# Last group's v units moved into the state stage, GpSimd additions in smaller pieces, and reordered turns, in a one-core language-model tower

**Profiler page.** How to read it: one execution, slowest core, us unless ns; L and a number is a source line. 1 busy time by engine, 2 the same in 40 slices (tenths; PEclk the granted TensorE clock), 3 DMA queues, 4 the chain that set the end, 5 groups by cost and what they waited for, 6 DMA issues and landing times.

```text
span 433.4 us, 8419 instructions
## 1 busy us (share of the span) xinstructions
PE 402.3 (93%) x2895; PEld 354.6 (82%) x2895; DVE 276.6 (64%) x609; ACT 243.7 (56%) x438; POOL 209.6 (48%) x234
## 2 busy tenths in 40 slices
PE   2979899899998988998999999999999999998996
PEld 2978788788678866887988888888898898897885
DVE  6866998889756688964654654654655555555333
ACT  4677878778886346633535536536436436435442
POOL 6776988821009176567346346336436445433000
PEclk9998999999999899998999999999999999999999
DMA  4351121299958981101301301301301301100101
GB/s 113 114 177 56 54 63 53 70 298 305 301 159 239 241 322 52 51 0 50 99 0 50 97 2 48 97 0 48 97 1 48 97 0 49 48 0 0 50 0 50
DMA packets 32924, 39.01 MB, mean 90 GB/s; under 512 B 3477, under 2 KB 29171, under 8 KB 32768
## 3 DMA queue, kind: packets, MB, share of 16 engines
q1 hardware_dynamic: 29760, 33.12, 24.8%
q0 software_dynamic: 3136, 5.52, 4.4%
HBM read 34.69 MB, written 8.65 MB: 100 GB/s over the span
## 4 chain that ended last, share of the span: by engine, by line
PE 52%; DVE 6%; ACT 2%; issue 0%; DVEq 0%; ACTq 0%
PE ps L1205 17%; PE ps L1206 17%; PE ps L1207 17%; DVE hid_lo L1142 3%; PE ps L1327 1%; DVE act_out L1136 1%; DVE sw_lo L1087 1%; ACT act_out L893 1%; DVE h2n L1030 1%; DVE h2nT_lo L1129 1%; ACT hid_hi L906 0%; DVE o_sb L1157 0%; ACT act_out L897 0%; ACT h2nT_hi L887 0%; DVEq L72 0%
## 5 line engine op out<-in xcount | busy, mean ns | idle before, releaser
L1142 DVE SCALAR_TENSOR_TENSOR hid_lo<-act_out,hid_hi 128x512 fp32r<-128x512 f32 x64 | 56.8, 889 | 55.9 <-ACT hid_hi L906 55.9
L893 ACT ACTIVATE act_out<-ps,vec 128x512 f32<-128x512 f32 x32 | 22.1, 689 | 89.5 <-PE ps L1207 89.5
L1136 DVE SCALAR_TENSOR_TENSOR act_out<-ps,vec,act_out 128x512 f32<-128x512 f32 x32 | 24.0, 750 | 52.3 <-ACT act_out L893 52.3
L715 POOL TENSOR_TENSOR h_sb<-h_sb,bias_e 128x256 f32<-128x256 f32 x32 | 24.9, 781 | 53.6 <-DVE h2n L1030 53.6
L1205 PE MATMUL ps<-h2nT_hi,sw_hi 128*128 128x512 f32 x128 | 50.1, 391 | 0.5 <-DVE sw_lo L1087 0.5
L1207 PE MATMUL ps<-h2nT_hi,sw_lo 128*128 128x512 f32 x128 | 50.0, 391 | 0.0
L1206 PE MATMUL ps<-h2nT_lo,sw_hi 128*128 128x512 f32 x128 | 50.0, 391 | 0.0
L708 POOL TENSOR_TENSOR zc_lo<-v_sb,zc_hi 128x256 fp32r<-128x256 f32 x32 | 29.4, 921 | 35.7 <-ACT zc_hi L883 35.7
L897 ACT ACTIVATE act_out<-ps,vec 128x512 f32<-128x512 f32 x32 | 22.1, 689 | 39.7 <-PE ps L1207 39.4
L575 POOL DMA_INDIRECT cat<-table_dram,x_ids x32 | 35.9, 1123 | 8.5 <-issue 5.9
L906 ACT ACTIVATE hid_hi<-act_out 128x512 fp32r<-128x512 f32 x64 | 39.7, 622 | 0.0
(11 more groups left out here) (136 smaller groups left out, 1262.9 us busy)
## 6 DMA issues: line engine op xcount, KB each, us to landing
toep_l<-kernel_rows_dram SPq DMA_DIRECT2D x14, 512.0 KB, 7.4
toep_r<-kernel_rows_dram SPq DMA_DIRECT2D x12, 512.0 KB, 7.7
h_rows_dram<-h_ring SPq DMA_DIRECT2D x32, 128.0 KB, 1.8
h_in<-h_rows_dram SPq DMA_DIRECT2D x8, 512.0 KB, 4.5
stage<-w_e_dram POOLq DMA_DIRECT2D x7, 512.0 KB, 3.7
out_dram<-o_sb SPq DMA_DIRECT2D x7, 512.0 KB, 3.2
bias_e<-rows_dram SPq DMA_DIRECT2D x1, 1024.0 KB
toep_r<-kernel_rows_dram SPq DMA_DIRECT2D x4, 256.0 KB, 6.2
```

What stands on the lines that cost most here:

```text
L715: nc.gpsimd.tensor_tensor(at, at, bias_e[:, bass.ds(e, 1), :].rearrange("p o c -> p (o c)"), ALU.add).then_inc(h2_biased, 1)
L893: nc.scalar.activation(act_out[:, n % 4, :], ps[bank][:, :], ACT.Silu, bias=vec[:, C_SB1 + j:C_SB1 + j + 1]).then_inc(act_done, 1)
L1136: nc.vector.scalar_tensor_tensor(act_out[:, n % 4, :], ps[bank + 1][:, :], vec[:, C_SB3 + j:C_SB3 + j + 1], act_out[:, n % 4, :], ALU.add, ...
L1142: nc.vector.scalar_tensor_tensor(hid_lo[:, n % 4, :], act_out[:, n % 4, :], 0.5 if kind == SHARED else 0.25, f32(hid_hi[:, n % 4, :]), ALU ...
```

**Old kernel.**

| | before |
|---|---|
| device time, median of 3 (lowest to highest) | 433.99 us (433.41 to 436.34) |
| profiled execution: its own time | 435.05 us |
| profiled execution: span | 433.4 us |
| busy PE / DVE / ACT / POOL | 402.3 / 276.6 / 243.7 / 209.6 us |
| mean granted PE clock | 0.988 |
| DMA moved | 39.01 MB |

**Reference program.**

```python
h = embed(x) * 16                                   # four tables, width 384 when laid side by side
n = layernorm(h)
x1 = n @ w1.T + w1_b
x_conv = silu(depthwise_conv3(x1))                  # along the sequence of 128
# scan over the 32 rows of the batch dimension is along axis 1 (128 steps), 16 states per channel:
#   s = s * sigmoid(A) + x_t * B ; y_t = sum(s * C) + D * x_t
v = silu(n @ v1.T + v1_b)
h = h + (ssm(x_conv) * v) @ w2.T + w2_b
n = layernorm(h)
shared = silu(n @ sw1 + sb1) * (n @ sw3 + sb3) @ sw2 + sb2
out = 0.5 * sum over the token's two experts of gelu(n @ w1[e] + b1[e]) @ w2[e] + b2[e]
return h + (shared + out) / 2
```

**Modification.** In the last group the projection order becomes x1 units (0, 2, 1, 3), then v units (0, 2, 1, 3). Its v units at places 6 and 7 are projected on PE after chunks 3 and 7 of the state stage, and evacuated on ACT there; its x turns 2 and 3 come after chunk 0, turn 3 in the bank of the h turns. The state stage then waits for 14 x parts. The projection weights move in SBUF, so that they outlive phase A; y_sb is split by halves. In phase A the x turns of step 6 stand ahead of the h turns, and in group 1 the low part of h pair 2 follows its turn directly instead of standing behind the next step's embedding work. On POOL the w2 bias is added in four pieces of 128x256 (before: one of 128x1024), spread over the slot, and the expert's low part is made in two pieces. In the last slot ACT makes the high part of unit 6 ahead of activation 7.

```diff
+LAST_PROJ = [(X1, 0), (X1, 2), (X1, 1), (X1, 3), (V, 0), (V, 2), (V, 1), (V, 3)]
+LATE_V = {3: 6, 7: 7}
...
-            if first and r == 6 or second and r in (0, 2):
-                out_.append(("hn_lo", 0, 0 if first else 1 + r // 2))
+            if first and r == 6 or second and r == 0:
+                out_.append(("hn_lo", 0, 0 if first else 1))
...
-                if pair == 3:
-                    out_.append(("hn_lo", 0, 3))
-            elif not first and r in (4, 6):
+                if pair >= 2:
+                    out_.append(("hn_lo", 0, pair))
+            if r == 6 and not (isinstance(i, int) and i == GROUPS):
+                behind("x", r, 3, True)
+            if not first and r in (4, 6):
                 add("hn", 0, (r - 4) // 2)
                 add("hn_lo", 0, (r - 4) // 2)
...
-            behind("x", r, 3, X1_AT)
-            behind("silu", r, 2, X1_AT)
+            x_behind = isinstance(i, int) and i == GROUPS and r >= 6
+            if not x_behind and r != 6:
+                behind("x", r, 3, True)
+            behind("silu", r, 2, True)
             add("mm", 2, 5 + r) if r < 3 else add("mm", 1, r - 3)
+            if x_behind:
+                behind("x", r, 3, True)
...
             toep_load(q)
-            if q == TRING:
+            if q == NQ - 1:
                 sp.wait_ge(mm_done, 8 * GROUPS)
                 sp.dma_start(first_row[:, :, :], ...
...
-            nc.gpsimd.tensor_tensor(ex_lo[to][:, :, :], stage[:, 2 * par:2 * par + 2, :], f32(ex_hi[to][:, :, :]),
-                                    ALU.subtract).then_inc(ex_done, 1)
+            for k in range(2):
+                last = nc.gpsimd.tensor_tensor(ex_lo[to][:, k, :], stage[:, 2 * par + k, :], f32(ex_hi[to][:, k, :]),
+                                               ALU.subtract)
+            last.then_inc(ex_done, 1)
...
         def mixer_1():
 
             mixer_lo(1, 0)
+            for g in range(GROUPS):
+                add_w2_bias(1, 1, g)
             mixer_lo(1, 1)
...
             mixer_lo(1, 3)
-            for g in range(2, GROUPS):
-                power_step(GROUPS + g, g, eps2_done, rstd2_done)
-                mixer_bias(0, 0, g - 1)
-            mixer_bias(0, 0, GROUPS - 1)
-            add_w2_bias(0, 2)
+            add_w2_bias(0, 2, 0)
+            mixer_bias(0, 0, 1)
+            add_w2_bias(0, 2, 1)
+            power_step(GROUPS + 2, 2, eps2_done, rstd2_done)
+            mixer_bias(0, 0, 2)
+            add_w2_bias(0, 2, 2)
+            mixer_bias(0, 0, 3)
+            power_step(GROUPS + 3, 3, eps2_done, rstd2_done)
+            add_w2_bias(0, 2, 3)
...
-                if g == GROUPS - 1 and times is not None:
-                    add_w2_bias(1 - par, times)
                 mixer_bias(e, par, g)
                 if g + 2 < GROUPS:
                     mixer_lo(e, g + 2)
+                if times is not None and g >= 2:
+                    add_w2_bias(1 - par, times, 2 * g - 4)
+                    add_w2_bias(1 - par, times, 2 * g - 3)
...
-        def add_w2_bias(par, times, row=w2_bias):
+        def add_w2_bias(par, times, g, row=w2_bias):
...
-            at = h_in[:, par, :, :]
-            nc.gpsimd.tensor_tensor(at, at, row[:, :, :].broadcast_to([P, GROUPS, D]), ALU.add).then_inc(h_biased, 1)
+            at = h_in[:, par, g, :]
+            nc.gpsimd.tensor_tensor(at, at, row[:, 0, :], ALU.add).then_inc(h_biased, 1)
...
-        add_w2_bias(1, 1)
         slot(0, 0, 2)
...
-                if n or before:
+                last_slot = isinstance(e, int) and e == RES - 1
+                if (n or before) and not (last_slot and n == UNITS - 1):
                     hidden_hi(*((e, n - 1) if n else (e - 1, UNITS - 1)))
+                if last_slot and n == UNITS - 2:
+                    hidden_hi(e, n)
...
-        pe.wait_ge(x_lo_done, 15)
+        pe.wait_ge(x_lo_done, 14)
...
             if q == 0:
+                x_turn(GROUPS - 1, 2, last_one=True)
                 x_turn(GROUPS - 1, 3, last_one=True)
+            if q in LATE_V:
+                project(GROUPS - 1, LATE_V[q], late=True)
             if q == NQ // 2 - 1:
                 pe.wait_ge(x_lo_done, 16)
             if q >= NQ // 2:
                 if q == NQ // 2:
                     pe.wait_ge(y_done, NQ)
+                if q == NQ // 2 + 2:
+                    pe.wait_ge(mm_evac, 8 * GROUPS)
                 y_turn(q - NQ // 2)
```

More of the change, by code:

```diff
@@ L63, with is_last, projection, x1_at @@
 X1_AT = [PROJ.index((X1, g)) for g in range(4)]
+LAST_PROJ = [(X1, 0), (X1, 2), (X1, 1), (X1, 3), (V, 0), (V, 2), (V, 1), (V, 3)]
+LATE_V = {3: 6, 7: 7}
+def is_last(i):
+    return isinstance(i, int) and i == GROUPS - 1
+def projection(i, at):
+    return (LAST_PROJ if is_last(i) else PROJ)[at]
+def x1_at(i, n):
+    return n if is_last(i) else X1_AT[n]
+def x1_part(i, n):
+    g = projection(i, x1_at(i, n))[1]
+    return g // 2, g % 2
 def slot_of(r):
@@ L126, in _tower @@
     hnT = sb(mem_a, "hnT", [P, 2, 2, HALVES, GTOK], F32R, L)
+    wv_hi = sb(mem_a, "wv_hi", [P, 2, HALVES, D], F32R, L)
+    wv_lo = sb(mem_a, "wv_lo", [P, 2, HALVES, D], F32R, L)
     hnT_hi, hnT_lo = hnT[:, :, 0, :, :], hnT[:, :, 1, :, :]
@@ L130, in _tower @@
     x_sil = sb(mem_a, "x_sil", [P, 4, 4, SEQ], F32, L)
-    wv_hi = sb(mem_a, "wv_hi", [P, 2, HALVES, D], F32R, L)
-    wv_lo = sb(mem_a, "wv_lo", [P, 2, HALVES, D], F32R, L)
     x_ids = sb(mem_a, "x_ids", [P, GROUPS, RES], I32, L)
@@ L157, in _tower @@
     mem_y = ExitStack()
-    y_sb = sb(mem_y, "y_sb", [P, BATCH, D], F32, L)
+    y_sb = sb(mem_y, "y_sb", [P, HALVES, BATCH, P], F32, L)
     mem_y.close()
@@ L287, in add, with behind @@
                 out_.append((name, i - back if back else i, index))
-        def behind(name, r, lag, positions=range(RES)):
-            at = (r - 3 - lag) % RES
+        def behind(name, r, lag, x1=False):
+            at, back = (r - 3 - lag) % RES, 1 if r >= 3 + lag else 2
+            group = i - back if isinstance(i, int) else None
+            positions = [x1_at(group, n) for n in range(4)] if x1 else range(RES)
             if at in positions:
-                add(name, 1 if r >= 3 + lag else 2, positions.index(at))
+                add(name, back, positions.index(at))
         first = isinstance(i, int) and i == 0
@@ L319, in phase_a @@
                 add("shift", back, pair + 1)
-            behind("conv_left", r, 1, X1_AT)
+            behind("conv_left", r, 1, True)
             if r % 2 == 0:
                 add("eps", 0, r - 2) if r else add("eps", 1, RES - 2)
-            behind("conv_right", r, 1, X1_AT)
+            behind("conv_right", r, 1, True)
             if first and r in (5, 7) or second and r in (1, 2):
@@ L377, in hnT_at, with turn_bank, x_bank, x_at @@
         return v[:, :, :, 2 * pair:2 * pair + 2]
[L379 to L383, removed]
+    def turn_bank(i, n):
+        return HNP if is_last(i) and n == 3 else XP
+    def x_bank(i, n):
+        return turn_bank(i, n)[:, :].rearrange("u (b c) -> u c b", b=4)
+    def x_at(t, i, n):
+        k, half = x1_part(i, n)
         return t[:, half * P:(half + 1) * P, bass.ds(8 * i + 4 * k, 4)]
@@ L395, in y_at @@
     def y_at(q, bank):
-        first = q * CH + bank * CH // 2
-        return y_sb[:, :, first:first + CH // 2]
+        first = q % (NQ // 2) * CH + bank * CH // 2
+        return y_sb[:, 1 - q // (NQ // 2), :, first:first + CH // 2]
     def yt_bank(u):
@@ L748, in mixer @@
                     mixer_lo(e, g + 2)
-        def add_w2_bias(par, times, row=w2_bias):
-            need(pool, h_back[par], 16 * times, half_set)
-            at = h_in[:, par, :, :]
-            nc.gpsimd.tensor_tensor(at, at, row[:, :, :].broadcast_to([P, GROUPS, D]), ALU.add).then_inc(h_biased, 1)
+                if times is not None and g >= 2:
+                    add_w2_bias(1 - par, times, 2 * g - 4)
+                    add_w2_bias(1 - par, times, 2 * g - 3)
+        def add_w2_bias(par, times, g, row=w2_bias):
+            if g == 0:
+                need(pool, h_back[par], 16 * times, half_set)
+            at = h_in[:, par, g, :]
+            nc.gpsimd.tensor_tensor(at, at, row[:, 0, :], ALU.add).then_inc(h_biased, 1)
         def slot(e, par, times, load=True, bias=True):
@@ L767, in _ @@
         pool.wait_ge(first_row_in, 16)
-        add_w2_bias(0, 1, first_row)
-        pool.wait_ge(h_biased, 1)
+        for g in range(GROUPS):
+            add_w2_bias(0, 1, g, first_row)
+        pool.wait_ge(h_biased, GROUPS)
         piece_lo(1)
@@ L837, in x_hi_part, with out_ @@
         def x_hi_part(i, u, last_one=False):
-            if isinstance(i, int) and i == GROUPS - 1 and u == 3 and not last_one:
+            if is_last(i) and u >= 2 and not last_one:
                 return
             need(act, x_turned, 4 * i + u + 1)
-            nc.scalar.copy(x_at(x_hi, i, u), x_bank()).then_inc(x_hi_done, 1)
-        def out_(i, at):
-            kind, g = PROJ[at]
```

(53 more changed lines are left out.)

**Forecast.** The prediction took PE to bound the end of phase A and fill the slots after 210 us; 3 us (state stage), 2 us (group 1) and 3 us (first slot) sum to 8 us, from 434 to 426 us, range 422 to 430 us.

**Outcome.** The edit saved 2.6% of the run time.

| | before | after |
|---|---|---|
| device time, median of 6 (lowest to highest) | 434.51 us (433.41 to 436.34) | 423.34 us (423.06 to 424.86) |
| ratio after to before, 95% interval | | 0.9744 (0.9715 to 0.9772) |
| span of the profiled execution | 433.4 us | 421.4 us |
| mean granted PE clock | 0.988 | 0.996 |

The kernel is 11.2 us faster; the two profiled spans differ by 12.0 us. The page of the kernel after: instruction totals, then the group of DVE low parts of the hidden units (count, busy time, mean of one in ns; idle before).

The account below looks back on a forecast made before the run.

Parts of the forecast that it names:

- the three places: End of phase A with the state stage, 3 us; group 1, 2 us; the first slot, 3 us: together 8 us.
- A long GpSimd addition holds up a DVE operation in the first slot; pieces free 3 us: First slot: a 2.37 us DVE low part under POOL's 2.40 us addition makes PE wait 1.98 us; quarter pieces gain 3 us.
- The slots after 210 us are full of PE work, which no part of the change shortens: Expert slots after 210 us: PE has work throughout, so no gain was counted there.
- The last slot's high part counts as nothing: Last slot: making the high part of unit 6 ahead of activation 7 was counted as no gain.
- DVE makes a low part late in group 1; freeing it is worth 2 us: Group 1: PE stands still 2.57 us before an h turn, behind embedding work on DVE; the new order gains 2 us.
- Two v units leave the end of phase A, cost little inside the state stage, and its end moves with its start: 3 us: End of phase A: two units of about 1.45 us move into PE's waits for matrices; the state stage ends 3 us earlier.
- The x turns in step 6 count as nothing: Phase A, step 6: putting the x turns ahead of the h turns was counted as no gain.

**Why the prediction was right, and where it fell short.**

The main cause of the outcome is GpSimd's smaller and better placed operations, which no longer hold up DVE low parts that PE waits for. With the bias additions and the expert's low part whole again, the kernel took 429.2 us instead of 423.3; by the ratios to the kernel before this is 5.7 of a gain of 11.1 us. In that run the eight expert slots were 5.67 us longer than with the change. The slots are one pass each through the experts for an eighth of the tokens. In the two traces of the change, 12.04 us apart, the rest is 2.54 us from phase A, 2.36 from there to the first slot, and 0.85 behind the last activation.

- *The predicted time, 426 us, was 2.7 us too long, and the measured 423.3 us lies in the range of 422 to 430.* The direction was right; the gain was forecast as 8 us and measured as 11.2. By the two traces the three places that the sum counted gave 8.0 us: phase A 2.54, the state stage 2.36, the first slot 3.06. What the sum left out are 4.1 us, in two steps that it set to nothing, and they carry the time well below 426 us.
- *"A long GpSimd addition holds up a DVE operation in the first slot; pieces free 3 us": right.* The traces show 3.06 us up to the second activation of slot 1. With whole additions put back, DVE's low part took 2.37 us again (0.70 with the change), PE waited 1.97 us for the turn, and the granted clock was 0.62 in the window behind it. The prediction took the low part to end just as the addition ends; it ended 0.55 us later, at 196.38 against 195.84 us. The clock's part is not fixed: with additions and low part whole, PE waited 1.96 us in the same place and the clock stayed at 1.00, and by the last activation of that slot 1.77 us were lost instead of the 3.23 of the kernel before.
- *"The slots after 210 us are full of PE work, which no part of the change shortens": wrong, and the largest miss.* From the second activation of slot 1 to the first of slot 7 the kernel gained 3.23 us (2.15 in slots 1 to 5, 1.08 in slot 6). The slices of nine tenths hid waits of 0.2 to 0.4 us, one in each of slots 1 to 5. The wait of 1.16 us in slot 6 was not hidden: the page of the kernel before shows eight tenths in its 37th slice, 390.0 to 400.9 us, and not nine in every slice from 210 us on (two slices of phase A, from 43 and from 76 us, have eight tenths as well), and its groups name what PE waited for. With whole additions the five losses returned one by one, 0.35 to 0.49 us; with the whole low part the 1.1 us of slot 6 returned. That group, from the page of the kernel before:

```profile
L1205 PE MATMUL ps<-sw_hi,hid_hi 128*128 128x256 f32 x128 | 38.0, 297 | 1.2 <-DVE hid_lo L1142 1.2
```

- *"The last slot's high part counts as nothing": wrong by 0.85 us.* The lead grows by that much from the last activation to the last matmul: 4.84 us before, 3.99 with the change. The profile of before had shown 0.60 us of PE waiting there for a low part. The stretch is 3.99 us in all eight traces that make the high part earlier, also in those with the GpSimd operations whole, so these are not the reason. The earlier high part itself was not undone on the chip.
- *"DVE makes a low part late in group 1; freeing it is worth 2 us": right in kind, in size 1.0 to 2.1 us.* With the old order the wait before the h turn was 2.51 us again (0.91 with the change), the clock was at 0.50 from 32 to 34 us, and the state stage started 2.13 us later. The kernel took 424.5 us, 1.2 us more by the medians and 1.0 by the ratios, with overlapping intervals, so the size is not settled.
- *"Two v units leave the end of phase A, cost little inside the state stage, and its end moves with its start: 3 us": mis-sized.* The start did move by 2.97 us with the units, but with all of them put back before the stage the kernel took 425.0 us, 1.7 us more by the medians and 0.7 by the ratios. The step that failed is the cost inside the stage: from the first state matmul to the first slot it took 43.7 us in the one trace of the change without late units and 44.2 to 46.3 us in the seven with them, so they took back 0.5 to 2.6 us. That the trace of the change gained 2.36 us there is partly luck: its waits for matrices inside the stage, 1.5 us, are the shortest of the seven (up to 3.2). PE's wait for matrices and the clock of 0.55 to 0.60 behind it remained, at 140 to 146 us. That the units' gain is taken back in full is not excluded by the times, and the small load of `first_row`, which the change moves behind the last matrices, was not tried in its old place.
- *"The x turns in step 6 count as nothing": not contradicted.* With the old order the kernel took 423.8 us, 0.5 us more, inside the measurement's spread.

The mechanism behind the main cause is seen in which DVE operations get longer. A low part reads two tiles in SBUF. Begun under a whole addition or a whole expert's low part of 2.4 us, it ended 0.55 us after that operation had ended, nearly its own 0.69 us (the median): it did little or nothing meanwhile. This was so in the kernel before, in slot 0 (2.37 us) and in slot 6 (2.82 us), and with whole additions put back. The gate, DVE's product of an activation and a result in PSUM, reads one tile in SBUF and one in PSUM, and all 32 of it took 743 to 752 ns in the run with whole additions, five of them begun over 1 us into a whole addition. The Trainium skill says this on the page "SBUF — State Buffer", section "Who interferes with whom": a VectorE instruction with two SBUF inputs contends with a GpSimd instruction that reads SBUF, the later one waits for the whole instruction, and an instruction with at most one SBUF input outside the two-port modes does not contend. The traces here agree, with 2.37 us under a 2.39 us addition and 0.72 us under four pieces. One tile in SBUF was not enough to stay free in every case: with the four pieces in a row, the norm, which reads one tile there, took 0.82 us instead of 0.41 and ended 0.15 us after the piece that it met. Whether it ran in a two-port mode, no trace shows.

The two GpSimd parts do not add up. Undone alone, the additions cost the slots 5.23 us and the low part 4.59; undone together 5.67. In slots 1 to 5 each undone part costs by another low part of DVE: one falls under the whole addition, a later one far enough under the expert's whole low part for PE to wait, but this second one only where the additions are spread, since two of their pieces then stand ahead of the expert's low part and delay it by 1 us.

**What to carry to other kernels.**

Look at an off-path engine's longest single operation and at what runs late under it: compare a DVE group's mean with its median, and where the mean is higher (889 against 692 ns here), find whose operation spans the long ones. Divide that operation, and also place the pieces where no DVE operation on the path waits, since pieces in a row at the old place lost again 3.39 of the 6.29 us that the slots had gained. Nine tenths in a slice is no proof of a full engine: small waits that recur in each turn of a loop are found by lining up the same instruction in every turn, and by the list of waits.

**What the hardware showed that was not expected.**

- One addition of 128x1024 on GpSimd took 2.40 us and four of 128x256 in a row 3.27 to 3.33 us. Half of the 0.9 us more is one piece of 1.18 us instead of 0.74, which met a low part of DVE: the hold-up works in both directions. The pieces gained time all the same.
- A wait of PE of about 2 us was followed by a granted clock of 0.62 in one run (196 to 200 us; 0.50, the lower level, in its first half) and of 1.00 in another (194 to 198 us), in the same place of the same slot. The cost of such a gap in clock is thus a range, from nothing to about 1.5 us here.
